# Masking eight probability tiles by selection on GpSimd and normalising later units on VectorE

### What does this kernel compute?

```python
# local attention: H, W = 16 heads of 8, windows of 64 queries that see 128 keys
scores = jnp.einsum('bhcqd,bhckd->bhcqk', qc, kcat) / HD ** 0.5
wq, jk, ci = jnp.arange(W), jnp.arange(2 * W), jnp.arange(C)
causal = wq[:, None] + W >= jk[None, :]
valid = ci[:, None, None] * W + jk[None, None, :] - W >= 0
scores = jnp.where(causal[None] & valid, scores, -jnp.inf)
attn = softmax(scores, axis=-1)
out = jnp.einsum('bhcqk,bhckd->bhcqd', attn, vcat)

x = x + local_attention(layernorm(x))          # before the projections: (x - mean) / sqrt(var + 1e-5)
x = x + cross_attention(layernorm(x), ctx, ctx, mask)
x = x + ffn(layernorm(x))
```

### Which lines change?

All eight tiles of a local unit are masked by a selection on GpSimd, and the masking product with its constant `tri_k` goes. The subtraction and the multiplication that normalise units 6 to 15 go from GpSimd to VectorE, as one tensor_scalar for each of two tiles, at beat 2 of a local and beat 4 of a cross iteration; GpSimd still makes `rstd`.

```diff
 class Local:
-    ST = 0
+    ST, NORM = 0, 2
 class Cross:
-    ST = 1
+    ST, NORM = 1, 4
...
 # TensorE, scores
-                        on_pe = k % 2 == 0
-                        if on_pe:
-                            nc.tensor.matmul(o.rearrange("p (h q) -> p h q", q=W), identb[:],
-                                             tri_k[:, min(c, 1), :].unsqueeze(1).to_broadcast([P, 8, W]),
-                                             start=True, stop=False, skip_group_check=True)
...
-                                                    start=not on_pe, stop=(not on_pe or x == 3), skip_group_check=True)
+                                                    start=True, stop=True)
...
 # TensorE, pv
-                        pe.wait_ge(s_kept, 4 * i + 2 * half + 2)
+                        pe.wait_ge(s_kept, 8 * i + 4 * half + 4)
...
 # VectorE, normalise (units 0 to 5 used it before)
-                        last = nc.vector.tensor_scalar(xn[:, u % 4, t, :], X[:, TPB * u + t, :], mv[:, u % 6, t, 0:1],
+                        last = nc.vector.tensor_scalar(xn[:, u % 4, t, :], X[:, TPB * (u % B) + t, :], mv[:, u % 6, t, 0:1],
...
 # VectorE, iteration
+                        if k == at.NORM and i + 6 < UNITS:
+                            normalise(i + 6)
...
 # GpSimd
-                def normalise(u):
-                    b, p, n = u % B, u % 6, 3 * (u - 6) + 12
-                    rstd_part(u, n)
-                    g.wait_ge(xT_ps, u - 3)
-                    nc.gpsimd.tensor_tensor(xc[:, u % 2], X[:, TPB * b:TPB * (b + 1), :],
-                                            mv[:, p, :, 0:1].to_broadcast([P, TPB, D]), ALU.subtract).then_inc(pool_ln, 1)
-                    g.wait_ge(pool_ln, n + 3)
-                    nc.gpsimd.tensor_tensor(xn[:, u % 4], xc[:, u % 2], rstd[:, p, :].unsqueeze(2).to_broadcast([P, TPB, D]),
-                                            ALU.mult).then_inc(normed, 1)
...
                     if i + 6 < UNITS:
-                        normalise(i + 6)
+                        rstd_part(i + 6, 2 * (i + 6))
                     if i + 5 < UNITS:
                         high_part(i + 5)
                     if local:
+                        keep(i, 0)
                         keep(i, 1)
                     if i + 5 < UNITS:
                         rest_part(i + 5)
                     if i + 5 < UNITS:
                         mid_part(i + 5)
                     if local:
+                        keep(i, 2)
                         keep(i, 3)
                     if i + 5 < UNITS:
                         low_part(i + 5)
                     if local:
-                        for k in (5, 7):
+                        for k in range(4, 8):
                             keep(i, k)
```

More of the change, by code:

```diff
@@ L110, in decoder_kernel @@
         tri_q = sb("tri_q", [P, W], BF16)
-        tri_k = sb("tri_k", [P, 2, W], BF16)
         ones = sb("ones", [P, P])
@@ L209, in decoder_kernel @@
         Q_READY, CONST_ALL = 1, 3
-        PC_IDENT, PC_ALL = 3, 9
+        PC_IDENT, PC_ALL = 3, 8
         BIAS_READY = 9
@@ L1177, in _ @@
                 link(nc.gpsimd.memset(tri_q[:], 0.0))
-                link(nc.gpsimd.memset(tri_k[:], 0.0))
                 nc.gpsimd.affine_select(out=causal[:], in_=causal[:], compare_op=ALU.is_ge, fill=MASKED,
                                         base=0, pattern=[[-1, P]], channel_multiplier=1)
-                for c in range(2):
-                    nc.gpsimd.affine_select(out=tri_k[:, c, :], in_=tri_k[:, c, :], compare_op=ALU.is_ge, fill=MASKED,
-                                            base=W * c, pattern=[[1, W]], channel_multiplier=-1)
                 for lo in (0, W):
```

### Where does the old version spend its time?

How to read it: one execution, slowest core, us unless ns; L and a number is a source line. 1 busy time by engine, 2 the same in 40 slices (tenths; PEclk the granted TensorE clock), 3 DMA queues, 4 the chain that set the end, 5 groups by cost and what they waited for, 6 DMA issues and landing times.

```text
span 301.1 us, 8588 instructions
## 1 busy us (share of the span) xinstructions
PE 277.6 (92%) x3306; PEld 180.1 (60%) x3311; DVE 221.7 (74%) x558; ACT 165.9 (55%) x333; POOL 142.1 (47%) x219
## 2 busy tenths in 40 slices
PE   5588989999999999999999999999989998999993
PEld 1455667887878777675656565555545454555551
DVE  6867656768767579887877787879663379998774
ACT  2441355555664545667767668668677832333322
POOL 6787988295595674849575400000063423330000
PEclk9959899999999999999999999999999999999998
DMA  5677577768367646434354400000000000000001
GB/s 183 185 211 220 139 200 215 229 185 254 118 210 210 200 130 184 131 107 136 98 151 130 126 3 1 3 1 3 0 3 2 1 1 11 17 17 27 20 17 35
DMA packets 34583, 30.97 MB, mean 103 GB/s; under 512 B 3020, under 2 KB 30572, under 8 KB 34416
## 3 DMA queue, kind: packets, MB, share of 16 engines
q1 hardware_dynamic: 33672, 29.99, 34.2%
q10 hardware_dynamic: 872, 0.44, 0.5%
HBM read 16.53 MB, written 13.63 MB: 100 GB/s over the span
## 4 chain that ended last, share of the span: by engine, by line
PE 66%; DVE 13%; issue 4%; POOL 4%; ACT 4%; DMA 4%; SPq 3%; ACTq 1%; DVEq 0%; POOLq 0%
PE ps L368 10%; PE ps L318 8%; PE ps L285 7%; PE ps L433 7%; PE ps L381 6%; PE ps L329 4%; DMA stack_parts<-low 3%; PE ps L408 3%; PE ps L271 2%; DVE negm L806 2%; ACT probs L633 2%; PE ps L392 2%; PE ps L324 2%; DVE probs L886 2%; DVE hm L873 2%
## 5 line engine op out<-in xcount | busy, mean ns | idle before, releaser
L806 DVE TENSOR_REDUCE negm<-ps 128x2 bf16<-128x512 f32 (+1 forms) x192 | 122.8, 689 | 46.5 <-PE ps L285 21.3
L633 ACT ACTIVATE probs<-ps 128x512 f32<-128x512 f32 x192 | 103.9, 610 | 32.4 <-PE ps L329 18.6
L318 PE MATMUL ps<-QT,KT 98*128 98x512 bf16 x128 | 47.5, 382 | 4.3 <-ACT probs L633 4.1
L285 PE MATMUL ps<-KT,QT 97*128 97x256 bf16 x256 | 47.7, 272 | 0.7 <-DVE negm L806 0.2
L433 PE MATMUL ps<-tapw,xqT 128*128 128x512 f32 x96 | 44.1, 592 | 0.3 <-issue 0.2
L285 PEld LDWEIGHTS ps<-KT,QT 97*128 97x128 bf16 x256 | 23.7, 98 | 15.4 <-DVE negm L806 3.3
L1049 POOL TENSOR_TENSOR ve<-mv,eps 128x2 f32<-128x2 f32 x8 | 1.6, 197 | 64.0 <-DVE mv L843 64.0
L368 PE MATMUL ps<-probs,V 128*32 128x256 f32 x512 | 30.9, 382 | 0.7 <-ACT probs L633 0.7
L671 ACT ACTIVATE probs<-ps 128x512 f32<-128x512 f32 x16 | 9.6, 598 | 33.2 <-PE ps L433 31.0
L433 PEld LDWEIGHTS ps<-tapw,xqT 128*128 128x128 f32 x96 | 18.2, 190 | 15.0 <-issue 14.4
L329 PE MATMUL ps<-QT,KT 98*128 98x128 bf16 x256 | 23.1, 219 | 0.0
(11 more groups left out here) (135 smaller groups left out, 503.6 us busy)
## 6 DMA issues: line engine op xcount, KB each, us to landing
stack_parts<-high SPq DMA_DIRECT2D x32, 192.0 KB, 3.3
QT<-stack_parts SPq DMA_DIRECT2D x32, 192.0 KB
KT<-stack_parts SPq DMA_DIRECT2D x16, 384.0 KB
stack_parts<-mid SPq DMA_DIRECT2D x32, 128.0 KB, 3.0
stack_parts<-low SPq DMA_DIRECT2D x16, 128.0 KB, 3.6
CT<-in_ctx_t_dram SPq DMA_DIRECT2D x1, 1024.0 KB, 7.9
out_dram<-probs SPq DMA_DIRECT2D x16, 64.0 KB, 1.5
tapw<-in_taps_dram SPq DMA_DIRECT2D x1, 768.0 KB, 6.1
```

What stands on the lines that cost most here:

```text
L285: last = nc.tensor.matmul(o[:, j * S:(j + 1) * S], QT[r, s, j, pr, t * P:(t + 1) * P], KT[r, s, pr, :], start=True, stop=True)
L318: last = nc.tensor.matmul(o.rearrange("p (j q) -> p j q", j=2), KT[r, s, pr, kt * P:(kt + 1) * P], QT[r, s, :, pr, :], start=True, stop=True)
L633: nc.scalar.activation(probs[:, k, :], bank(n % 3), ACT.Exp, scale=SCALE).then_inc(s_exp, 1)
L806: nc.vector.tensor_reduce(dst, src, AX.X, ALU.max, negate=True).then_inc(m_max, 1)
```

### What were the times without the change?

| | before |
|---|---|
| time, median of 2 runs | 303.86 us |
| the profiled execution, its own time | 302.82 us |
| span of the profile | 301.1 us |
| TensorE (PE), busy | 277.6 us, 92% |
| VectorE (DVE), busy | 221.7 us, 74% |
| ScalarE (ACT), busy | 165.9 us, 55% |
| GpSimd (POOL), busy | 142.1 us, 47% |
| mean granted TensorE clock | 0.979 |

### What was predicted before the run?

TensorE was taken to set the pace in local iterations, with GpSimd's loop binding the middle ones after the change. The sum, 1.0 + 0.8 - 2.55, about -0.8 us, gave 303.1 us, range 300 to 306.

### Did it help?

New time over old: 1.0177, so slower.

The changed kernel took 310.37 us, the median of its runs, against 303.9 us for the kernel before on the same chips. The ratio is 1.0177 with a 95% interval of 1.0129 to 1.0225: the change made the kernel slower, by about 5.4 us by the ratio. The medians take in executions of a second, slower state and the ratios leave them out, so the two can differ. In a second measurement, beside other kernels on one chip, it was 310.43 against 304.43 us, a ratio of 1.0199 (1.0145 to 1.0253).

A forecast was written before the change was run, and what follows sets the result against it.

The forecast's parts named there:

- TensorE's saving: Local iterations: 32 masking matmuls removed at about 0.21 us each, 0.85 us an iteration, 6.8 us if nothing else binds.
- GpSimd's loop: Local iterations: second PV half, projection, copies, split and eight selections before the next second half, about 11.65 us; TensorE alone 10.6.
- The four middle iterations ... lose about 0.2 us each: Middle local iterations: GpSimd's loop of about 11.65 us replaces about 11.5 us, so they gain nothing and lose 0.2 us each.
- Iteration 0 ... may lose about 1 us: First iteration: GpSimd's work starts late behind its constants, for a loss of about 1 us.
- The 0.85 us that the second iteration was to keep: Long second iteration, where GpSimd idles 4.67 us: it may keep TensorE's saving of 0.85 us.
- The change acts in the eight local iterations: Scope of the prediction: the change takes effect in the eight local iterations, where TensorE sets the pace.
- may keep 0.85 us each: The long second and the last two local iterations: each may keep TensorE's saving of 0.85 us.
- VectorE gains two short operations in gaps that it now waits out: VectorE in the local iterations: the two added operations fall into its waiting time; no cost in us was given.
- The way to the other side: Late selections and delayed maxima cost half a microsecond in each of eight iterations, about 308 us; slower by over 2%: chance 0.05.

### Why was the prediction wrong?

Forecast were 303.1 us and a range of 300 to 306; the kernel took 310.37 us, by the ratio 1.8% over the kernel before. **The main cause:** the change asks for time of GpSimd and VectorE where they have none to give, in two places. At the start GpSimd is late with constants, and behind them come both rstd, for which VectorE now waits, and four first selections instead of two; TensorE starves and its clock falls. With GpSimd's 1.9-us mask row put off by one iteration and nothing else, the changed kernel fell from 310.43 to 305.33 us on one chip. In iterations 7 to 9 TensorE waits for VectorE's row maxima, and the normalisation delays them; with the last four units normalised on GpSimd again, the stretch between VectorE's residual additions of iterations 6 and 9 took 40.49 us instead of 43.05, as against 40.76 in the kernel before. With both edits together the kernel took 302.11 us on the same chip (0.9862 of the kernel before, 0.9802 to 0.9922); four executions on another chip gave 1.0111 (1.0034 to 1.0188), so a gain over the kernel before isn't settled.

- **TensorE's saving** of 0.21 us for each masking product: the products went, but of the 6.8 us little shows. With selections everywhere and the late units normalised on GpSimd, iterations 7 to 9 take 0.27 us less than before.
- **GpSimd's loop** of 11.65 us (a second PV half, the projection, the split and eight selections): its mechanism and size hold. Undisturbed, iterations 4 and 5 took 11.7 to 11.8 us, where the kernel before took 11.74 us, and the next PV half started 0.14 us behind the eighth selection. In the traces the loop is what ends TensorE's wait there, so the removed products gave nothing in the middle.
- **"The four middle iterations ... lose about 0.2 us each":** the 0.2 us come from a base of 11.5 us, the time between two GpSimd starts; between residuals a middle iteration of the kernel before took 11.74 us, so the loop by itself costs nothing. What was lost there comes from elsewhere. Iterations 2 to 5 took 49.55 us against 46.95 in the profiled execution of the changed kernel, 2.6 us more, of which 1.8 us in iteration 4 are TensorE's wait for the row of maxima that comes by DMA, which other executions of the same code don't have there. What every trace of the changed kernel has, with either edit or without, is iteration 3 at 12.5 to 12.7 us, where VectorE's small constant work meets the selections. In the timelines of that stretch, first of VectorE before:

```profile
69.25 0.85 DVE L958 TENSOR_SCALAR probs<-probs,identf 3x768 bf16<-3x768 bf16 x2
```

then of all engines after (the same operation is L954 there):

```profile
69.78 3.37 POOL L1090 TENSOR_SCALAR_AFFINE_SELECT probs<-probs 128x512 f32<-128x512 f32 x4
...
70.97 0.93 DVE L952 TENSOR_TENSOR probs<-probs 3x768 bf16<-3x768 f32 x1
...
71.94 1.42 DVE L954 TENSOR_SCALAR probs<-probs,identf 3x768 bf16<-3x768 bf16 x2
...
73.29 1.10 PE L375 MATMUL ps<-probs,V 128*32 128x64 f32 x64 [1.47 <-POOL probs L1090]
```

  Four selections took 3.37 us instead of 2.50, and TensorE stood 1.47 us. Most of it is the third, 1.42 us long from 71.00 us, which began just behind VectorE's tensor_tensor (0.93 us, against 0.94 before); VectorE's pair behind it took 1.42 us instead of 0.85. That this is the whole loss of iteration 3 was not tried by a run.
- **"Iteration 0 ... may lose about 1 us":** here the prediction saw GpSimd's late start and only its selections. It missed that VectorE now waits for rstd with the maxima behind it (2.72 and 3.48 us in two executions), and that TensorE's idle gaps are followed by about 6.8 us, in the other execution 10 us, at 1.2 GHz. Measured at the residual addition of iteration 1, the start lost 2.45 us in the trace. By the times, putting the mask row off gave back 5.1 us, while in the kernel before the same edit gave nothing measurable (0.9982, 0.9942 to 1.0021). VectorE's wait isn't needed for such a loss: with the selections alone and GpSimd normalising, TensorE stood 1.19 us for the normalised x and 3.08 us for selections and its clock fell too. In another execution of a kernel with the same start TensorE stood only 0.15 and 1.82 us and kept its clock, so this loss isn't the same in every execution. The 0.85 us that the second iteration was to keep don't show either: up to the residual of iteration 2 another 0.23 us are lost.
- **"The change acts in the eight local iterations", the last two of which "may keep 0.85 us each", and "VectorE gains two short operations in gaps that it now waits out":** this is the step that failed most clearly. Iteration 6 kept 0.51 us, but iterations 7, 8 and 9 lost 0.82, 0.33 and 1.14 us: they took 43.05 us against 40.76, 2.29 us more. Of the three units normalised in that stretch two fall in the cross iterations 8 and 9, which the prediction left out. VectorE's six operations there took 3.9 us, at 0.70 us each instead of the shortest 0.335, and TensorE's wait for the maxima rose from 2.0 us on its weight loads to 7.2 us, with 3.2 us more on its matmuls. VectorE's idle time there was real (it stood 6.3 us before maxima in the kernel before), but it lay behind TensorE's scores, and what delays a maximum delays the next scores. With the late units back on GpSimd the stretch took 40.49 us.
- **The way to the other side**, late selections and delayed maxima for 308 us, names both mechanisms that came true; but it spread half a microsecond evenly over eight iterations, where the loss sits at the start and in iterations 7 to 9, and it was given too small a chance.

Either half of the change alone was slower too: the normalisation alone 1.0119 (1.005 to 1.0189), the selections alone 1.0197 (1.0129 to 1.0265). The intervals overlap, so which half costs more isn't shown. With the selections alone GpSimd has them on top of the normalisation, and three iterations took 13.1 to 13.2 us; so moving the normalisation did relieve GpSimd, in the iterations between those where it hurt.

### What carries over to other kernels?

Before work is moved to an engine with idle time, cut the trace by iteration and ask what ends that idle time in each: here VectorE had room in the middle iterations and little where later units' maxima run ahead, and a move bounded to the iterations with room, with GpSimd's mask row out of its way, took 302.11 us on a chip where the whole move took 310.43 and the kernel before 304.43; on a second chip it wasn't faster than the kernel before. An operation that moves to another engine brings its input's producer along as a new wait, so look at the first iteration, where that producer is busy with constants. And a gap in TensorE's work is priced with the clock behind it, not by its own length alone: here some 6.8 us at half clock followed gaps of 1.48 and 1.82 us.

### What did the runs show of the hardware?

- Where a VectorE operation on SBUF and a GpSimd selection overlap, one of them can grow; in two cases of the changed kernel's trace it is the one that began later. A selection that began 0.04 us behind a VectorE tensor_tensor with both inputs in SBUF took 1.42 us instead of 0.67, while the tensor_tensor kept its 0.93 us. In iteration 0 the second tensor_scalar of the normalisation began at 37.78 us, 0.05 us behind a selection, and took 0.70 us instead of the shortest 0.335, while the selection kept its 0.67 us. The Trainium skill, "SBUF — State Buffer", section "Who interferes with whom", says that a VectorE operation in a mode that uses both its ports and a GpSimd operation exclude each other for a whole instruction; the trace agrees in that this tensor_scalar ended 0.08 us behind the selection, and the mode of the operations isn't seen in it.
- TensorE's granted clock went to 0.50 behind two gaps of 1.48 and 1.82 us with matmuls between them, and in another execution of the same kernel behind one of 2.17 us, ahead of the next gap of 1.45 us (38 to 40 us at 0.77, the second gap from 40 us); with the selections alone it fell behind gaps of 1.19 and 3.08 us. With gaps of 1.15 and 0.35 us, or 0.15 and 1.82 us, it stayed at 1.00.
